# Table lookups by one-hot products: one float32 product or three bfloat16 parts

## What was changed

The one-hots are written in bfloat16. VectorE splits the k table of the layer once into three bfloat16 tables: the table rounded, the remainder rounded, and the rest. Each float32 lookup becomes three bfloat16 matmuls with the same one-hot, added up in float32 in the same bank. The rooms in `big` are laid out anew for the smaller one-hots and the three tables.

```diff
-        HOTS, PICKED, PLACES = ([2 * PER[l] * P for l in range(2)], ...
+        HOTS, PICKED, PLACES = ([PER[l] * P for l in range(2)], ...
...
-                    big[0:TN, hots_at:hots_at + HOTS[l]].rearrange("p (k q e) -> p k q e", k=2, q=PER[l]),
+                    big[0:TN, hots_at:hots_at + HOTS[l]].bitcast(BF16).rearrange("p (k q e) -> p k q e", k=2, q=PER[l]),
...
-                    if l == 1:
-                        last = pe.matmul(bank[6 + k][:, m * KCOLS:(m + 1) * KCOLS], place_hots[:, k, m, :],
-                                         qk_node[0:TN, :, R:2 * R], start=True, stop=True)
-                    else:
-                        table = qk_node[0:TN, :, R * H:2 * R * H].rearrange("p t (r h) -> p r t h", r=R)
-                        for first, places in found_places(m):
-                            last = pe.matmul(places, place_hots[:, k, m, :], table[:, first:first + places.shape[1]],
-                                             start=True, stop=True)
+                    if m == 0 and g == 0:
+                        pe.wait_ge(s["k_parted"], l + 1)
+                    for i, third in enumerate(thirds):
+                        if l == 1:
+                            last = pe.matmul(bank[6 + k][:, m * KCOLS:(m + 1) * KCOLS], place_hots[:, k, m, :], third,
+                                             start=(i == 0), stop=(i == 2))
+                        else:
+                            table = third.rearrange("p (t r h) -> p r t h", t=NT, r=R)
+                            for first, places in found_places(m):
+                                last = pe.matmul(places, place_hots[:, k, m, :], table[:, first:first + places.shape[1]],
+                                                 start=(i == 0), stop=(i == 2))
...
+                rest = picked[0:TN].rearrange("p k x -> p (k x)")[:, 0:KCOLS * H]
+                table = qk_node[0:TN, :, R * H:2 * R * H]
+                dve.wait_ge(s["qk_copied"], 2 + (WT if l == 0 else 0) + NT)
+                link(nc.vector.tensor_copy(thirds[0].rearrange("p (t x) -> p t x", t=NT), table))
+                link(nc.vector.tensor_tensor(rest.rearrange("p (t x) -> p t x", t=NT), table,
+                                             thirds[0].rearrange("p (t x) -> p t x", t=NT), ALU.subtract))
+                link(nc.vector.tensor_copy(thirds[1], rest))
+                link(nc.vector.tensor_tensor(rest, rest, thirds[1], ALU.subtract))
+                nc.vector.tensor_copy(thirds[2], rest).then_inc(s["k_parted"], 1)
+                dve.wait_ge(s["k_parted"], l + 1)
                 place_hot(0)
```

More of the change, by code:

```diff
@@ L239, in rgat_kernel @@
         SUM = DC // 2 * HALF
-        HOTS, PICKED, PLACES = ([2 * PER[l] * P for l in range(2)], [2 * KCOLS * (PER[1] if l else HM) for l in range(2)],
+        SUMS_AT = [PER[0] * P + 2 * KCOLS * HM + 6 * FOUND[0], 0]
+        SUMS_END = [at + 3 * R * SUM for at in SUMS_AT]
+        HOTS, PICKED, PLACES = ([PER[l] * P for l in range(2)], [2 * KCOLS * (PER[1] if l else HM) for l in range(2)],
                                 [PER[l] * P // 2 for l in range(2)])
+        THIRD = [NT * R * h + NT * R * h % 2 for h in HEADS]
         def looking_room(l):
             if l == 0:
+                thirds_at = SUMS_END[0]
+                assert thirds_at + 3 * THIRD[0] // 2 <= ALPHA_AT
                 hots_at, picked_at, sel_at = 0, HOTS[0], HOTS[0] + PICKED[0]
@@ L250, in looking_room @@
                 hots_at, picked_at, sel_at = ALPHA_AT + RL, AMAX_AT + RL, K_AT + STEPS
+                thirds_at = hots_at + HOTS[1]
+                assert thirds_at + 3 * THIRD[1] // 2 <= AMAX_AT
                 places_at = [AMAX_AT + RL + PICKED[1], K_AT + STEPS + 6 * FOUND[1]]
@@ L253, in looking_room @@
             return ([big[:, at:at + PLACES[l]].bitcast(BF16) for at in places_at],
-                    big[0:TN, hots_at:hots_at + HOTS[l]].rearrange("p (k q e) -> p k q e", k=2, q=PER[l]),
+                    big[0:TN, hots_at:hots_at + HOTS[l]].bitcast(BF16).rearrange("p (k q e) -> p k q e", k=2, q=PER[l]),
                     big[:, picked_at:picked_at + PICKED[l]].rearrange("p (k x) -> p k x", k=2),
-                    [big[:, sel_at + i * FOUND[l]:sel_at + (i + 1) * FOUND[l]] for i in range(6)])
-        SUMS_AT = [HOTS[0] + PICKED[0] + 6 * FOUND[0], 0]
-        SUMS_END = [at + 3 * R * SUM for at in SUMS_AT]
+                    [big[:, sel_at + i * FOUND[l]:sel_at + (i + 1) * FOUND[l]] for i in range(6)],
+                    [big[0:TN, thirds_at + i * THIRD[l] // 2:thirds_at + (i + 1) * THIRD[l] // 2].bitcast(BF16)[:, 0:KCOLS * HEADS[l]]
+                     for i in range(3)])
         assert max(SUMS_END) <= ALPHA_AT
@@ L453, in rgat_kernel @@
                    "brow_loaded w_loaded k_turned e_turned S_built flat_copied flat_turned "
-                   "q_used places_hot looked k_taken k_found halves_out x_summed w_summed").split()}
+                   "q_used places_hot looked k_taken k_found k_parted halves_out x_summed w_summed").split()}
         for n, k in (("x_loaded", U), ("pair_loaded", 2), ("places_loaded", 2), ("staged_stored", SG)):
@@ L844, in dense @@
                             between[u]()
-                place_hots = looking_room(l)[1]
+                place_hots, thirds = looking_room(l)[1], looking_room(l)[4]
                 def look_up(g, m):
@@ L1616, in _ @@
                     dve.sem_inc(s["k_taken"], 2)
-                places, place_hots, picked, (sel, sel_i, sel_t, sel_y, sel_n, sel_p) = looking_room(l)
+                places, place_hots, picked, (sel, sel_i, sel_t, sel_y, sel_n, sel_p), thirds = looking_room(l)
                 found = slice(0, FOUND[l])
```

## The program it belongs to

```python
xr = jnp.einsum('nd,rdf->rnf', x, W)
oi = xr[etype, dst]
oj = xr[etype, src]
qi = oi @ q
kj = oj @ k                      # 4 heads in layer one, 1 in layer two
alpha = jax.nn.leaky_relu(qi + kj, 0.2)
m = jax.ops.segment_max(alpha, dst, num_segments=n_nodes)
e = jnp.exp(alpha - m[dst])
...                              # a = e / z[dst]
out = jax.ops.segment_sum(msg, dst, num_segments=n_nodes)
```

## The kernel as it stood

| | |
|---|---|
| median of 3 runs | 2503.82 us (2500.18 to 2504.06) |
| profiled execution | 2502.35 us, span 2500.7 us, granted clock 0.989 |
| PE busy | 2436.3 us (97%) |
| DVE, ACT, POOL busy | 1368.2, 1057.9, 1603.6 us |
| chain that ended last | PE 92% (dense products L954 32%, L839 7%; lookups L860 1%, L855 1%) |
| DVE addition of 125x384 from banks (L1740) | 553 ns each |

### Profiler output for the unedited kernel

The page is one execution under the profiler, slowest core; times in us unless marked ns, Lnnn a source line. Parts: engine busy times, 40 slices in busy tenths (PEclk is TensorE's granted clock), DMA queues, the critical chain, the costliest instruction groups (busy, mean ns, idle before and its releaser), DMA issues.

```text
span 2500.7 us, 42701 instructions
## 1 busy us (share of the span) xinstructions
PE 2436.3 (97%) x10313; PEld 1696.5 (68%) x10313; DVE 1368.2 (55%) x2633; ACT 1057.9 (42%) x2986; POOL 1603.6 (64%) x1671
## 2 busy tenths in 40 slices
PE   7999999999989999999989999999998999999998
PEld 3755666666589999999976556666554555555554
DVE  7738566655588888888885323343331332332232
ACT  1111000000179999999975110000002566666664
POOL 1277777767377777777735776666713777777774
PEclk9899999999999999999999999999999999999999
DMA  9542333322289999989843212222225999999996
GB/s 308 180 128 60 90 101 108 97 77 78 63 286 324 322 315 315 318 309 325 300 149 101 87 54 78 87 85 82 67 73 164 341 336 344 331 347 344 337 336 234
DMA packets 164379, 505.14 MB, mean 202 GB/s; under 512 B 55699, under 2 KB 61372, under 8 KB 164031
## 3 DMA queue, kind: packets, MB, share of 16 engines
q0 software_dynamic: 95664, 354.41, 41.8%
q1 hardware_dynamic: 54449, 143.18, 17.8%
q10 hardware_dynamic: 14156, 6.11, 1.1%
HBM read 423.99 MB, written 79.53 MB: 201 GB/s over the span
## 4 chain that ended last, share of the span: by engine, by line
PE 92%; DMA 3%; DVE 2%; POOL 2%; issue 1%; ACT 0%; DVEq 0%; ACTq 0%; SPq 0%; POOLq 0%
PE banks L954 32%; PE banks L992 23%; PE banks L1012 11%; PE banks L1016 11%; PE banks L839 7%; PE banks L670 3%; PE banks L860 1%; POOL q_fill L1384 1%; PE banks L855 1%; DMA big<-in_W_turned 1%; DMA big<-q_fill 1%; PE banks L733 1%; POOL big L1397 1%; PE banks L663 1%; PE banks L681 1%
## 5 line engine op out<-in xcount | busy, mean ns | idle before, releaser
L1422 POOL DMA_INDIRECT ring<-xr_table,row_idx x704 | 667.7, 948 | 306.2 <-PE banks L992 97.3
L1397 POOL DMA_INDIRECT big<-k_table,row_idx x700 | 682.2, 975 | 276.0 <-issue 203.3
L1201 ACT ACTIVATE work<-work,wE 128x125 f32<-128x125 f32 x1760 | 552.8, 388 | 37.1 <-DVE work L1858 22.2
L954 PE MATMUL banks<-work 128*125 128x384 f32 x1440 | 497.1, 488 | 0.0
L992 PE MATMUL banks<-ring,work 128*125 128x193 f32 x2816 | 471.3, 327 | 7.4 <-ACT work L1201 7.4
L992 PEld LDWEIGHTS banks<-ring,work 128*125 128x125 f32 x2816 | 464.9, 187 | 7.6 <-issue 7.6
L1875 DVE TENSOR_TENSOR big<-big,banks 125x772 f32 x440 | 421.6, 958 | 64.4 <-PE banks L992 55.2
L1740 DVE TENSOR_TENSOR ring<-ring,banks 125x384 f32<-125x384 f32 x300 | 165.9, 553 | 447.7 <-PE banks L954 446.6
L954 PEld LDWEIGHTS banks<-work 128*125 128x125 f32 x1440 | 263.5, 188 | 167.6 <-issue 0.2
L954 PE MATMUL banks<-big,work 128*125 128x384 f32 x1080 | 373.3, 488 | 0.0
L1223 ACT ACTIVATE work<-rel,wE 128x125 f32<-128x125 f32 x440 | 216.3, 492 | 233.9 <-PE banks L1016 224.8
(11 more groups left out here) (267 smaller groups left out, 1993.2 us busy)
## 6 DMA issues: line engine op xcount, KB each, us to landing
xr_table<-ring SPq DMA_DIRECT2D x75, 337.8 KB
xr_table<-ring SPq DMA_DIRECT2D x75, 336.9 KB
work<-in_L_gnn_W SPq DMA_DIRECT2D x36, 384.0 KB, 6.0
ring<-xr_table,row_idx POOLq DMA_INDIRECT x704, 5.0
big<-k_table,row_idx POOLq DMA_INDIRECT x700, 2.4
work<-in_x_turned SPq DMA_DIRECT2D x25, 375.0 KB, 5.2
out<-work SPq DMA_DIRECT2D x25, 336.0 KB
work<-in_x SPq DMA_DIRECT2D x23, 336.0 KB
```

The costliest lines, as they stand in the source:

```text
L954: last = pe.matmul(bank[b][0:TN, 0:HALF], left_side(left, pair)[:, c, :], right_side(l, left, r)[:, c, :], start=(left in ("A11", "S1", "S ...
L1201: last = nc.scalar.activation(one_hots[l][:, slot, h, :], hot[:, slot, :], ACT.Copy, scale=wE[:, bass.ds(st, 1), h:h + 1].rearrange("p a b ...
L1397: nc.gpsimd.indirect_dma_start(k_at(l, st), None, ktab[l], bass.IndirectOffsetOnAxis(ap=row_idx[:, st:st + 1], axis=0)).then_inc(s["k_gath ...
L1422: nc.gpsimd.indirect_dma_start(row_slot(l, st % GS), None, xrtab[l], bass.IndirectOffsetOnAxis(ap=row_idx[:, st:st + 1], axis=0)).then_inc ...
```

## Measured

New time over old: 0.996, so close to no change.

The kernel takes 2493.13 us (median of 8 runs, 2489.39 to 2495.68) against 2503.29 us before (8 runs): ratio 0.996, 95% interval 0.9949 to 0.9971, 10.2 us less. The forecast was 2490 us, with 2480 to 2505 as its range. The profiled execution took 2491.86 us, span 2490.2, granted clock 0.989.

The account below looks back on a forecast made before the run. The prediction took PE to bound the kernel where the change acts, in both dense stages. Its terms, 9 us from layer one plus 6 from layer two minus 1 for GpSimd, gave 14 us less: 2490 us, 2480 to 2505 in 8 of 10 cases.

Parts of the forecast that it names:

- its two terms: Lookups between dense products: 9 us less in layer one and 6 us less in layer two.
- the microsecond set aside for GpSimd: GpSimd's gathers of k are paced by the products and may return a microsecond, taken as 1 us off the gain.
- The string of products bounds the time, and a saving in it reaches the end: Both dense stages: unbroken products on the chain of waits, lookups between them, PE the bound; 14 us less in sum.
- Layer one saves 9 us: Layer one's lookups, bound by columns: 900 bfloat16 columns at 0.42 ns take 1.13 us, 0.42 us less a turn.
- Layer two saves 6 us: Layer two's 108 lookups, bound by weight loads: if these halve, an estimate, three parts take 0.16 us.
- VectorE's splitting is hidden: Five operations a layer, some 2 us, before the first sums of x; slack was expected to hide most of it.
- The strongest way to the slower side: Short bfloat16 matmuls cost 0.108 us: layer two 12 us more, layer one some 3 saved, 2512 us; slower given 0.14.

Follow-up runs that it names:

- one part, three and six: The changed kernel with only the first bfloat16 part in every lookup took 2486.92 us; unchanged, 2493.13; with its three parts multiplied twice over, 2533.86.

## Afterwards

### Why the prediction was right in sum and where two of its steps missed

The main cause of the gain: PE was the bound in both dense stages, and the lookups' own time between the products fell. In layer one the lookups of a turn went from 1.55 to 14.84 - 13.58 = 1.26 us, in layer two from 1.30 to 14.64 - 13.58 = 1.06 us. Over 24 and 18 turns that is 7.0 + 4.3 = 11.3 us; the two stretches in the trace are shorter by 6.77 and 4.43 us, and the span by 10.5 us. The forecast had 14 us less and 10.2 us came: a quarter of each of its two terms did not come, the microsecond set aside for GpSimd was not needed, and the wide range held the time.

- **The string of products bounds the time, and a saving in it reaches the end: right.** No later stage gave anything back: from the last 90 records of layer two's products to the end it is 626.49 us before and 626.79 after.
- **Layer one saves 9 us, since a bfloat16 column takes 0.42 ns: mis-sized, 6.8 us measured.** The direction and its reason held: 900 columns in two float32 records take 1.51 us at 0.84 ns a column, and in three bfloat16 parts less. But a bfloat16 column takes 0.455 ns: 2700 columns took 1.23 us, also when all lookups of a turn stood together. The forecast halved a time of a stretch at a granted clock of 0.50 (25 matmuls of 125 columns in 2.63 us, 0.84 ns a column). The kernel before had the number itself, a little later in its chain of waits, at a granted clock of 1.00:

```profile
34.96 1.43 PE banks L733 x25
36.39 0.47 PE banks L690 x6
36.85 1.40 PE banks L681 x4
```

1.43 / 25 / 125 is 0.458 ns a column. At 0.455 ns layer one's term is 1.51 - 1.23 = 0.28 us a turn, 6.7 us (the short piece of 100 columns adds 0.03 to 0.04 us a turn before and after alike).

- **Layer two saves 6 us, since weight loads bound it and halve: mis-sized, 4.4 us measured, and for another reason.** Float32 records of 75 columns were bound at 0.109 us each, as forecast, where the columns of one record take 0.063 us (the forecast puts that time to two records). The forecast guessed that these loads halve, and took three parts at 0.16 us. In bfloat16 the weight loads don't bind at all: each part takes 0.035 us, near its columns' time (75 x 0.455 = 0.034), so three take 0.11 us. What was overlooked stands behind them: the next dense product takes 2.01 us in place of 1.94. With one part, three and six the lookup costs 0.105, 0.177 and 0.28 us, so 0.07 us of it is a price for each return to the float32 products. That 0.177 us came near the forecast's 0.16 is luck: its mechanism isn't the one at work. Putting the six lookups of a turn together, so that PE returns once, cut the turn from 14.64 to 14.25 us and the time to 2486.32 us; the same regrouping with float32 lookups changed nothing (2504.14 us against 2505.44, ratio 0.9995, interval 0.9986 to 1.0005).
- **What the price of a return is: the load of the products' weights, read from the trace and not shown by a run of its own.** In the kernel after, the load of the next product's weights (125 columns, float32) starts 2 ns behind the start of the last lookup piece, and the product's second load starts 0.106 us behind the first, whether that piece has 75 columns or 100. The lines of the weight loads (PEld) in layer two, the last two of a lookup and then the product's first two:

```profile
1483.37 0.14 PEld L866 LDWEIGHTS banks<-big 125*128 125x128 bf16 x2 [0.23 <-issue]
1483.44 0.29 PEld L965 LDWEIGHTS banks<-big,work 128*125 128x125 f32 x2
```

A load's record lasts 0.19 us, so the two that end after 0.29 us start 0.106 us apart; elsewhere in the product they start 0.322 us apart, as its matmul records do. A last piece of 75 columns takes 0.033 us of the 0.106, one of 100 takes 0.045, and the product's first record holds the rest: its successor starts 0.396 and 0.384 us behind it in place of 0.322. The price is therefore 0.07 us behind 75 columns and 0.06 behind 100. Behind 300 columns, which take 0.133 us and cover the load, it is absent (0.326). That is also why regrouping gave layer one nothing: two of its three visits end with 300 columns, and the one that ends with 100 stays. The short float32 records wait for their own loads, 0.111 us apart, wherever they stand. The Trainium skill's page "TensorE: Matmul & The Clock Gate", section "LDWEIGHTS (loading the stationary operand)", puts a load at the number of columns / 1.2 ns, which is by estimate 104 ns for the products' 125 columns and 107 ns for the lookups' 128. The trace is near it with 0.106 and 0.111 us. The Trainium skill's section "Weight-path perf modes — Fast Weight Load (FWL) and DoubleRow" of the same page has faster loads for weights of 128 columns in types other than float32; the 0.035 us of a part with its load agrees.
- **VectorE's splitting is hidden: right.** Layer one's products still start in the moment when the plain ones end (192.92 + 50.51 = 243.43 us, as the chain has it). The five operations of the splitting run from 237.14 to 239.42 us, ahead of that moment, three of them at 457 to 472 ns each; layer two's end at 1424.93 us, 40 us ahead of its first such product.
- **GpSimd's gathers of k may return a microsecond: not in this kernel, and close.** The transposes of k waited 0.9 us for them before and 0.8 after, but GpSimd's own idle time behind dense products fell from 62.2 to 44.5 us. With one part in place of three, layer one's turn fell to 14.03 us, and PE then waited 14.9 us for the gathers.
- **The strongest way to the slower side, that a short bfloat16 matmul costs 0.108 us as a float32 record does: it fell.** It costs 0.035 us.

### What to carry to other kernels

Taking a float32 product apart into three bfloat16 ones saves only the difference of 2 x 0.84 and 3 x 0.455 ns a column (0.31 ns, a fifth) where columns bind; more is in it where the weight loads of short float32 matmuls bind (75 columns fell from 0.217 to 0.105 us, the return left out). Keep short bfloat16 matmuls together rather than between float32 products with weights of 125 columns: each return behind 75 columns cost 0.07 us here, and grouping was worth 7 us, two thirds as much as the change. Ask what runs out next: another 0.8 us a turn, and GpSimd's gathers set the time of layer one.

### What the runs showed that I had not expected

A bfloat16 column took 0.455 to 0.467 ns at a granted clock of 1.00, in pieces of 75, 125 and 300 columns, while the float32 records took 0.323 us for 384 columns, 0.420 ns for each of two steps a column. Why it isn't 0.42 ns stays open.

In the run with one part, the 14.9 us in which PE stood cost more than themselves. The chain behind the wait, that run's and then the kernel after's:

```profile
637.25 13.09 PE banks L965 x36
```

```profile
639.44 11.61 PE banks L965 x36
```

The same 36 records took 1.48 us longer. PE had stood for 14.9 us, and the granted clock was 0.50 (1.2 GHz) from 637.25 to 640.00 us and 0.99 to 1.00 (2.4 GHz) from there to 650.34; in the kernel after it was 1.00 over the same records.
